# Normed rows stored as they are, and turned a chunk ahead in the scan stage

**Trace summary.** The page is one execution under the profiler, slowest core; times in us unless marked ns, Lnnn a source line. Parts: engine busy times, 40 slices in busy tenths (PEclk is TensorE's granted clock), DMA queues, the critical chain, the costliest instruction groups (busy, mean ns, idle before and its releaser), DMA issues.

```text
span 5368.0 us, 80403 instructions
## 1 busy us (share of the span) xinstructions
PE 4922.4 (92%) x22548; PEld 3279.6 (61%) x22548; DVE 4685.4 (87%) x5838; ACT 2783.6 (52%) x4598; POOL 3950.0 (74%) x2047
## 2 busy tenths in 40 slices
PE   5899999999999799899999989989989998999967
PEld 2688888888888555555555555555555555555544
DVE  9676676676676699999999999999999999999997
ACT  3111111111111476777667676777767766767754
POOL 5233333333323499999999999999999999999996
PEclk9999999999999899999999999999999999999989
DMA  3111111111111323323232332323323233333221
GB/s 117 40 44 39 43 43 39 43 43 39 43 43 37 117 91 98 100 90 100 91 110 89 98 94 91 117 86 100 92 92 111 84 102 99 99 93 98 82 88 64
DMA packets 300128, 427.93 MB, mean 80 GB/s; under 512 B 36513, under 2 KB 130721, under 8 KB 295634
## 3 DMA queue, kind: packets, MB, share of 16 engines
q1 hardware_dynamic: 299730, 423.44, 25.6%
HBM read 350.94 MB, written 72.40 MB: 79 GB/s over the span
## 4 chain that ended last, share of the span: by engine, by line
DVE 19%; issue 15%; PE 15%; POOL 8%; ACT 8%; DVEq 1%; DMA 0%; SPq 0%; POOLq 0%; ACTq 0%
DVE hs L1411 12%; DVE acc L1425 6%; POOL v L1176 5%; PE mm L1476 3%; PE ht L1545 3%; ACT decay L1366 3%; PE mm L1485 3%; PE mm L1533 2%; POOL hw L1186 2%; PE mm L1517 1%; PE yw L1555 1%; DVEq L1020 1%; PE mm L1493 1%; ACT L1262 1%; ACT L1377 1%
## 5 line engine op out<-in xcount | busy, mean ns | idle before, releaser
L1176 POOL TENSOR_TENSOR v<-u,b_rep 128x1024 f32<-128x1024 f32 x1024 | 2401.2, 2363 | 133.2 <-DVE hs L1411 97.3
L1366 ACT ACTIVATE decay<-dt,a_neg 128x512 f32<-128x512 f32 x2048 | 1393.8, 688 | 833.4 <-DVE hs L1411 820.2
L1545 PEld LDWEIGHTS ht<-ident,hs 128*128 128x128 f32 x6400 | 779.0, 144 | 1100.1 <-issue 660.8
L1411 DVE TENSOR_TENSOR_SCAN hs<-decay,carry,v 128x512 f32<-128x512 f32 x1024 | 1281.8, 1268 | 28.4 <-ACT decay L1366 13.5
L1411 DVE TENSOR_TENSOR_SCAN hs<-decay,v 128x512 f32<-128x512 f32 x1024 | 1218.9, 1207 | 58.7 <-POOL hw L1186 17.7
L1545 PE MATMUL ht<-ident,hs 128*128 128x128 f32 x6400 | 1011.7, 282 | 233.1 <-DVE acc L1425 108.0
L1425 DVE SCALAR_TENSOR_TENSOR acc<-ht,c_now,acc 128x512 f32<-128x512 f32 x1600 | 1157.0, 723 | 9.5 <-PE ht L1545 8.8
L686 ACT ACTIVATE sg<-gate 128x512 f32<-128x512 f32 (+1 forms) x192 | 108.1, 563 | 1332.9 <-PE up L732 1332.9
L1186 POOL TENSOR_TENSOR hw<-hs,c_rep 128x512 f32<-128x512 f32 x448 | 571.7, 1276 | 19.2 <-DVE hs L1411 10.4
L1533 PE MATMUL mm<-w_out,yt 128*128 128x512 f32 x1024 | 505.5, 599 | 9.2 <-ACT xb L1247 5.8
L1493 PE MATMUL mm<-w_in,x_z 128*128 128x512 f32 x1024 | 501.4, 597 | 0.0
(11 more groups left out here) (156 smaller groups left out, 7972.6 us busy)
## 6 DMA issues: line engine op xcount, KB each, us to landing
b_rep<-ssm_d SPq DMA_DIRECT2D x512, 256.0 KB, 3.5
w_out<-in_L_attn_W_out SPq DMA_DIRECT2D x32, 1024.0 KB, 7.2
rtb<-res_d SPq DMA_DIRECT2D x128, 256.0 KB, 4.2
tap_diag<-tap_d SPq DMA_DIRECT2D x120, 256.0 KB, 3.6
c_rep<-ssm_d SPq DMA_DIRECT2D x448, 64.0 KB, 3.4
xt<-in_L_attn_x SPq DMA_DIRECT2D x64, 256.0 KB, 2.8
xnt_d<-xntb SPq DMA_DIRECT2D x64, 256.0 KB, 2.7
rt<-in_L_attn_x SPq DMA_DIRECT2D x64, 256.0 KB, 2.6
```

The costliest lines, as they stand in the source:

```text
L1176: nc.gpsimd.tensor_tensor(v[k % 2][:, j:j + 2, :], u[g][:, j:j + 2, :], b_rep[k % 4][:, :].unsqueeze(1).broadcast_to([P, 2, CL]), ALU.mult ...
L1366: nc.scalar.activation(decay[n % 3][:, :], dt[g][:, j, :], ACT.Exp, scale=a_neg[:, GD * g + j, s:s + 1]).then_inc(decay_ready, 1)
L1411: nc.vector.tensor_tensor_scan(h[k % 2][:, j, :], decay[n % 3][:, :], v[k % 2][:, j, :], carry[:, s, GD * g + j:GD * g + j + 1] if c.secon ...
L1545: last = nc.tensor.transpose(ht[add_no[k, t] % 2][:, j, :], h[k % 2][:, j, t * P:(t + 1) * P], ident[:, :])
```

**Old kernel.**

- median of 3 runs: 5371.71 us
- profiled execution: 5369.77 us, span 5368.0 us
- busy over the span: PE 92%, DVE 87%, ACT 52%, POOL 74%
- feed-forward stage, per tile (56 tiles in 1500 us): 26.8 us
- granted TensorE clock, 150 to 1650 us / 3600 to 5200 us: 0.99 / 0.97

**Reference program.**

```python
x = L0_attn_x                                    # (8, 1024, 512), float32
xn = layernorm(x)
x = x + mamba(xn) + ffn(xn)

# mamba: D_INNER 1024, D_STATE 16, D_CONV 4
x_branch, z = split(xn @ W_in)                   # the in-projection
xc = silu(causal_depthwise_conv(x_branch) + conv_b)
B, C, dt = split(xc @ W_x);  dt = softplus(dt + dt_bias)
h = h * exp(dt * A) + (dt * xc) * B              # scan over the 1024 tokens
y = (sum_s h * C + xc * D) * silu(z)
mamba = y @ W_out

# ffn: every operand is quantised to FP4 in blocks of 16 and dequantised
ffn = fp4_linear(silu(fp4_linear(xn, w_gate)) * fp4_linear(xn, w_up), w_down)   # 512 -> 1408 -> 512
```

**Patch.**

`phase_a` no longer turns the plain normed rows: it stores them as they are to a new tensor `xn_d`. `phase_b` loads the four row tiles of the chunk after the next, turns them on TensorE (`tr`), has ScalarE copy them into `x_in` (`tr`, `tr_late`), and stores `x_in` to `xnt_d`, from where `x_z` is loaded as before. `phase_w` stores chunk 0 to `xnt_d`. The rest of the diff renames semaphores and renumbers PSUM banks.

```diff
 phase_w, store_ends
+            sp.wait_ge(x0_copied, NT)
+            sp.dma_start(xnt[0], x0[:, :, :]).then_inc(ends_stored, 16)
...
 phase_a, sync
-                sp.wait_ge(xnt_copied, turned.at(1, 1))
...
-                sp.dma_start(dest, xntb[:, :, :]).then_inc(xnt_stored, 16)
+                sp.wait_ge(ln_vec, turned.at(4, 4))
+                sp.dma_start(rows(xn_d, turned), xn[:, :]).then_inc(xn_stored, 16)
...
 phase_a, vector, before xn is written
-                dve.wait_ge(x_turned, t.plus(-1).at(2, 1))
+                dve.wait_ge(xn_stored, t.plus(-1).at(16, 16))
...
 phase_a, scalar
-                act.wait_ge(x_turned, after.at(2, 1))
-                nc.scalar.activation(xntb[:, :, :], turn[turn_bank(t, NT)][:, :, :],
-                                     ACT.Copy).then_inc(xnt_copied, 1)
...
 phase_a, tensor
-            if after.exists(TILES):
-                turn_x(t, 0)
             if t.exists(TILES):
                 gate_up(t, 2)
             if after.exists(TILES):
-                turn_x(t, 1)
+                turn_x(t)
...
 phase_b, MM
-    MM = [(0, "ip", 0), (4, "ip", 1),
+    MM = [(1, "ip", 0), (4, "ip", 1),
...
-          (105, "xd", 0, 1), (106, "wo", 0, 3), (109, "xd", 0, 2), (111, "z", 1, 0), (114, "z", 1, 1),
-          (118, "xd", 0, 3), (119, "z", 1, 2), (122, "z", 1, 3)]
+          (105, "xd", 0, 1), (106, "wo", 0, 3), (109, "xd", 0, 2), (110, "tr", 0), (111, "z", 1, 0),
+          (114, "z", 1, 1), (114, "tr", 1), (118, "xd", 0, 3), (118, "tr", 2), (119, "z", 1, 2), (122, "z", 1, 3), (125, "tr", 3)]
...
 phase_b, ACT_AT
+    ACT_AT = {0: [("tr_late", 3)],
...
+              113: [("xd", 0, 2), ("relu", 0, 2)], 114: [("relu", 0, 3), ("tr", 0)], 116: [("z", 1, 0)], 120: [("z", 1, 1), ("tr", 1)],
+              121: [("xd", 0, 3)], 122: [("tr", 2)], 124: [("z", 1, 2)], 127: [("z", 1, 3)]}
...
 phase_b, SP_AT
+    SP_AT = {1: [("x_store",)], 2: [("w_out", 1), ("load", 1, 0), ("load", 1, 1)],
...
-             15: [("store", 1, 3), ("w_out", 0)], 16: [("tap", 6)], 17: [("tap", 7), ("x_in",)], 19: [("tap", 0)],
+             15: [("store", 1, 3), ("w_out", 0)], 16: [("tap", 6)], 17: [("tap", 7), ("row", 0), ("row", 1)], 19: [("tap", 0)],
...
-             31: [("x_z",)]}
+             26: [("store", 0, 1), ("load", 0, 2)], 27: [("load", 0, 3)], 28: [("store", 0, 2)], 29: [("store", 0, 3), ("row", 2)],
+             31: [("x_z",), ("row", 3)]}
...
 phase_b, sync
+        def load_row(o, t):
+            if o.exists(NC):
+                wait(sp, tr_done, o.at(NT, t - 1))
...
+                sp.dma_start(x_row[t % 2][:, :], row).then_inc(row_loaded[t % 2], 16)
...
+            elif what == "x_store":
+                o = c.plus(1)
                 if o.exists(NC):
-                    wait(sp, ip_done, o.at(ND, 0))
-                    sp.dma_start(x_in[:, :, :], chunk_of(xnt, o)).then_inc(x_in_loaded, 16)
+                    wait(sp, x_copied, o.at(NT, NT))
+                    sp.dma_start(chunk_of(xnt, o), x_in[:, :, :]).then_inc(x_stored, 16)
             elif what == "x_z":
                 o = c.plus(1)
                 if o.exists(NC):
                     wait(sp, z_done, o.at(8, 0))
+                    wait(sp, x_stored, o.at(16, 16))
                     sp.dma_start(x_z[:, :, :], chunk_of(xnt, o)).then_inc(x_z_loaded, 16)
...
 phase_b, scalar
+            if what in ("tr", "tr_late"):
+                t = args[0]
+                wait(act, ip_done, o.at(ND, 0))
+                wait(act, x_stored, o.at(16, 0))
+                wait(act, tr_done, o.at(NT, t + 1))
+                nc.scalar.activation(x_in[:, :, t * P:(t + 1) * P], mm[bank_of("tr", t)][:, :].rearrange("p (k t) -> p k t", k=KH),
+                                     ACT.Copy).then_inc(x_copied, 1)
...
 phase_b, tensor
-                    wait(pe, x_in_loaded, o.at(16, 16))
+                    wait(pe, x_copied, o.at(NT, NT))
...
+            elif what == "tr":
+                t, = args
+                wait(pe, row_loaded[t % 2], o.at(32, 16 * (t // 2) + 16))
+                for k in range(KH):
+                    made, done = nc.tensor.transpose(bank[:, k * P:(k + 1) * P], x_row[t % 2][:, k * P:(k + 1) * P],
+                                                     ident[:, :]), tr_done
```

More of the change, by code:

```diff
@@ L152, in scale_back, with phase_w @@
                            scale.unsqueeze(2).broadcast_to([P, width // QB, QB]), ALU.mult).then_inc(self.quantised, 1)
-def phase_w(nc, ctx, w_gate, w_up, w_down, conv_w, gu, wd, ident, tap_d, x, W_in, conv_b, W_x, xc_d, halo_d, ssm_d):
+def phase_w(nc, ctx, w_gate, w_up, w_down, conv_w, gu, wd, ident, tap_d, x, W_in, conv_b, W_x, xc_d, halo_d, ssm_d, xnt):
     H, I = w_gate.shape[1], w_gate.shape[0]
@@ L307, in _ @@
             sp.wait_ge(xc_stored[p], 16 * (ND // 4))
-        sp.wait_ge(ends_stored, 64)
+        sp.wait_ge(ends_stored, 80)
     @block.gpsimd
@@ L469, in _, with phase_a @@
                 early_unit(*unit)
-def phase_a(nc, ctx, x, gu, wd, ident, res, xnt):
+def phase_a(nc, ctx, x, gu, wd, ident, res, xn_d):
     T, H = x.shape
@@ L477, in phase_a @@
     TILES = T // P
-    CH = xnt.shape[3] // P
     JS = [(a, min(a + 512, I)) for a in range(0, I, 512)]
@@ L496, in phase_a @@
     q_small, q_m = sb("q_small", [P, 3, H // QB]), sb("q_m", [P, H])
-    xntb = sb("xntb", [P, KH, P])
     xqt = [[sb(f"xqt{p}{s}", [P, KH, P], F32R) for s in range(2)] for p in range(2)]
@@ L513, in phase_a @@
     qx_sems, qh_sems = ([sem(f"{q}_{n}") for n in ("scaled", "normed", "rounded", "quantised")] for q in ("qx", "qh"))
-    x_turned, xnt_copied, xq_hi, xq_lo = sem("x_turned"), sem("xnt_copied"), sem("xq_hi"), sem("xq_lo")
-    xnt_stored = sem("xnt_stored")
+    x_turned, xq_hi, xq_lo = sem("x_turned"), sem("xq_hi"), sem("xq_lo")
+    xn_stored = sem("xn_stored")
     gu_done, sg_ready, h_ready = sem("gu_done"), sem("sg_ready"), sem("h_ready")
@@ L541, in turn_bank @@
     def turn_bank(t, k):
-        return (t.p * (NT + 2) + k) % 2
-    assert (NT + 2) % 2 and NT == 3
+        return (t.p * (NT + 1) + k) % 2
+    assert NT == 3
     def rows(dram, t):
@@ L566, in part @@
             if turned.exists(TILES):
-                sp.wait_ge(xnt_copied, turned.at(1, 1))
-                c = turned.p * P
-                dest = (xnt[turned.q, :, :, c:c + P] if isinstance(turned.q, int) else
-                        xnt[bass.ds(turned.q, 1), :, :, c:c + P].rearrange("o p k t -> (o p) k t"))
-                sp.dma_start(dest, xntb[:, :, :]).then_inc(xnt_stored, 16)
+                sp.wait_ge(ln_vec, turned.at(4, 4))
+                sp.dma_start(rows(xn_d, turned), xn[:, :]).then_inc(xn_stored, 16)
         over_tiles(sp, part, 2, 3)
-        sp.wait_ge(xnt_stored, 16 * TILES)
+        sp.wait_ge(xn_stored, 16 * TILES)
         for p in range(2):
@@ L621, in low_x @@
             hi, lo = xqt[after.p % 2]
-            nc.vector.tensor_tensor(lo[:, :, :], turn[turn_bank(t, NT + 1)][:, :, :],
+            nc.vector.tensor_tensor(lo[:, :, :], turn[turn_bank(t, NT)][:, :, :],
                                     hi[:, :, :].bitcast(F32), ALU.subtract).then_inc(xq_lo, 1)
@@ L669, in part @@
                 if t.exists(TILES):
-                    pool.wait_ge(x_turned, t.at(2, 2))
+                    pool.wait_ge(x_turned, t.at(1, 1))
                 q_x.normalise(nc.gpsimd, xn[:, :], H, after)
@@ L708, in part @@
                 high_h(t, 2)
-            if after.exists(TILES):
-                if t.exists(TILES):
-                    act.wait_ge(xnt_stored, t.at(16, 16))
-                act.wait_ge(x_turned, after.at(2, 1))
-                nc.scalar.activation(xntb[:, :, :], turn[turn_bank(t, NT)][:, :, :],
-                                     ACT.Copy).then_inc(xnt_copied, 1)
             if t.exists(TILES):
@@ L717, in part @@
             if after.exists(TILES):
-                act.wait_ge(x_turned, after.at(2, 2))
-                nc.scalar.activation(xqt[after.p % 2][0][:, :, :], turn[turn_bank(t, NT + 1)][:, :, :],
+                act.wait_ge(x_turned, after.at(1, 1))
+                nc.scalar.activation(xqt[after.p % 2][0][:, :, :], turn[turn_bank(t, NT)][:, :, :],
                                      ACT.Copy).then_inc(xq_hi, 1)
@@ L759, in turn_h, with turn_x @@
                 pe.wait_ge(hq_lo, two.at(NT, 1))
-            elif t.exists(TILES):
[L761 to L774, removed]
+            elif g == 1 and t.exists(TILES):
+                pe.wait_ge(xq_lo, t.at(1, 1))
+            elif two.plus(-1).exists(TILES):
+                pe.wait_ge(hq_lo, two.plus(-1).at(NT, 3 - g))
+            turn_blocks(turn[turn_bank(t, g)], h[two.p], *TG[g]).then_inc(h_turned, 1)
+        def turn_x(t):
+            after, two = t.plus(1), t.plus(-2)
+            pe.wait_ge(q_x.quantised, after.at(1, 1))
+            if two.exists(TILES):
+                pe.wait_ge(hq_lo, two.at(NT, 2))
+            elif t.exists(TILES):
+                pe.wait_ge(xq_lo, t.at(1, 1))
```

(77 more changed lines are left out.)

**After the run.** The edit cost 0.91% of the run time.

The changed kernel takes 5419.52 us (median of 4 runs, 5417.19 to 5420.97) against 5370.98 us: ratio 1.0091 with a 95% interval of 1.0078 to 1.0103, 48.5 us slower. Forecast were 5390 us and a range of 5355 to 5422.

The account below looks back on a forecast made before the run. TensorE was taken to set the pace in the feed-forward stage, VectorE in the scan stage. 5371.7 - 30 (feed-forward) + 42 (chunk-end stalls) + 6 (added work) = 5390 us, range 5355 to 5422.

Parts of the forecast that it names:

- The direction and the place: Chunk ends of the scan stage: TensorE stalls for the fourth row tile behind x_z; slower by over 0.2%, chance 0.62.
- The price of a chunk end: Scan stage: TensorE waits 5 to 6 us, VectorE loses about 3 us, in 14 chunks: 42 us.
- 2 us of slack: Chunk end: the slack of VectorE's add, about 2 us, to be taken off TensorE's wait of 5 to 6 us.
- the add that was named: Chunk end: VectorE's add at 3137.89, said to need a state transpose that comes after TensorE's stall.
- The gain of the feed-forward stage: Feed-forward stage: four transposes per tile leave TensorE, 0.47 us of weight loads each tile, 30 us over 64 tiles.
- The added work in the scan stage: Scan stage: 16 transposes and four copies per chunk fit into gaps, 0.4 us a chunk, about 6 us in all.
- The way to a faster result: Loop edges: VectorE's wait for GpSimd absorbs half the stalls, 5363 us, or all, 5342; faster by over 0.2%, chance 0.17.

**Why the prediction was right, and where it missed.**

The main cause of the measured outcome is one wait. The fourth row tile of a chunk is loaded behind x_z, the 1 MB load for the z half of the next chunk; x_z waits for the chunk's last z product, and TensorE needs the row tile directly after that product. It stood 6.0 us at each of 14 chunk ends, and VectorE, which sets the pace, stood behind it. With the two transfers swapped and nothing else changed, the kernel took 5351.16 us and not 5419.52: the wait costs 68.4 us, more than the whole loss of 48.5.

- **The direction and the place were right.** Said was that the loss lies at the chunk ends, in that transfer, and not in the added work. That no state transpose (TensorE turning a state of the scan, for VectorE's add) overtakes the waiting ones is what made it dear. By the Trainium skill, page PSUM — Partial Sum Buffer, section Engine vs sequencer instructions, matmuls start and complete in program order. The trace agrees: TensorE idled 6.10 us before the four row transposes, and the state transposes that VectorE needed came right behind them.
- **The size was not.** The forecast was a loss of 18 us, and 48.5 were measured. The time lies 2.5 us inside the upper end of the range, 5422 us; that the range held is owed to its width, and to luck.
- **The price of a chunk end is the step that was mis-sized.** Said were a wait of 5 to 6 us, 2 us of slack, 3 us lost, 42 us in all; measured are 68.4 us, 4.9 us an end. In the timeline of one end, 8.1 us pass from the end of the z product (3139.41) to the start of the add (3147.50), and VectorE's own work covers 3.3 us of them (to 3142.70); the 4.8 us left are its idle time. The slack was thus larger than said, and the 2 us did not follow from the trace of the kernel before, where 5.0 us lie between the end of that product (3132.84) and the add that was named (3137.89). But the delay was longer too: 6.1 us of wait, and 2.0 us for two groups of four transposes behind it (3145.52 to 3147.50). The sum has no term for those 2.0 us.
- **The gain of the feed-forward stage**, said to be 30 us: 26.9 us, measured with that part of the change alone (5343.66 us), with an interval of 19 to 37 us that holds 30 too. The term was 0.47 us a tile, the time of four weight loads; by the two traces a tile got shorter by 24.4 us over 63 steps between its adds, 0.39 us.
- **The added work in the scan stage**, said to cost 6 us, 0.4 us a chunk: 7.5 us, the difference between the swapped kernel and the one with the feed-forward part alone. But it is not spread over the chunks. The traces of these two are 1.5 us apart at the last feed-forward add (1772.7 and 1771.3), 8.7 us at the same scan late in the first chunk (1956.13 and 1947.39) and 8.8 us at the end of their spans (5351.2 and 5342.4), so that nearly all of it falls in the first chunk. There TensorE waited 5.3 us (swapped) and 5.0 us (changed kernel) for W_in, whose load now stands behind the four row loads of the start; the kernel before had no such wait. At the later chunks nothing lasting is added: an idle of 0.98 us near step 116 of 128 comes off the idle at the next chunk's start, 0.51 us in place of 1.51.
- **The way to a faster result**, said to be that VectorE waits for GpSimd at the loop edge anyway (the chunk end where the program jumps back to the start of its loop) and so absorbs half of the stalls, did not happen. At a loop edge of the changed kernel VectorE idled 4.80 us before its last add and then again 2.89 us before the next scan. In the kernel with the swap that second wait was 2.86 us, in the kernel before 3.11 and 2.67 us at two such edges. It starts only after the last add, whenever that ends, so an earlier wait does not use it up. At that edge of the changed kernel it was no wait for GpSimd, whose last instruction had ended at 3149.62 by the trace, while the scan began at 3151.14. A page of the Trainium skill fits such a wait: Runtime: NRT & Kernel Launch, section Instruction fetch mechanics, has a taken branch out of the loaded window wait for its instructions. No run here tells that from another cause, so the cause of this wait stays open. It stands at five of the 14 chunk ends, not at seven. What an earlier wait does use up is the wait for GpSimd at ends inside the loop, 0.51 us in the swapped kernel and none in the changed one.

Put together: -26.9 + 7.5 + 68.4 = 49.0 us, which is 5419.52 - 5370.53. The three terms are differences along one chain of kernels, so that their sum comes out is no test of them. What tests the largest is the trace: VectorE's adds waited 68.5 us longer than in the kernel before (71.0 against 2.5), and the swap alone gave back 68.4.

**What to carry to other kernels.**

A transfer that a busy in-order engine needs next is placed by what its issue waits for: look at the instruction ahead of it on the issuing queue, not only at its own conditions. Here swapping two neighbouring issues turned a loss of 48.5 us into a gain of 19.4. When work moves between stages, price the moved work and the new waits apart, and count what still stands on the waiting engine between the end of the wait and the result that others need.

**What the runs showed of the hardware beside this.**

The same 256 KB row load lands later behind x_z: issued 0.6 us behind it at 3140.04, it let TensorE go on at 3145.52, 5.5 us on; issued at 3121.83, still after the z product but ahead of x_z (the kernel with that order took 5372.32 us), it let TensorE go on at 3125.18, 3.4 us on. These views hold all 60 row loads of a kernel, of which 14 stand behind x_z in the changed one (tile x_row over the span, changed kernel and then swapped; minimum, median, maximum):

```profile
DMA to landing us min/median/max: 2.5/3.4/5.6
```

```profile
DMA to landing us min/median/max: 2.5/2.7/4.6
```

TensorE also came out of its stand at a lower clock. In the view by stretch of the changed kernel the granted clock was 1.00 until 3140 us; after the stand of 6.10 us it was 0.50, that is the 1.2 GHz level:

```profile
3130.00:3140.00 10.00, 9.09 (x38) 4.43 (x36) 10.00 (x12) 4.43 (x7) 9.29 (x5) 1.00 0.01 2
3145.00:3148.00 3.00, 1.94 (x8) 1.57 (x8) 0.50 (x1) 1.35 (x3) 3.00 (x2) 0.50 0.26 90
```

The four row transposes and the four state transposes took 1.09 and 1.06 us there; in the kernel that loads the row tile after the z product but ahead of x_z they took 0.63 and 0.60, behind a stand of 3.52 us. That puts about 0.9 us more between the landing and VectorE's add (1.98 us from the first row transpose to the add, against 1.10). It fits that the changed kernel, whose waits for row tiles sum to 85.5 us against 44.9 us there, takes 47.2 us longer, more than the 40.6 us of added wait; no run sets the clock apart from the wait. The fall itself is not new: the kernel before has it at its loop edges, where TensorE idles 5.49 us and its next four state transposes take 1.11 us, but there VectorE's add comes right behind a scan and waits for nothing.
